# A fused attention and ternary feed-forward layer: transposes by DMA, the first bias added in PSUM, and a stepped read of the convolution tap

### Which function is being tuned?

```python
# one sample: x is [4096, 1024]
h = layernorm(x) * (1 + ca) + sa
x = x + ga * attn(h)          # in_proj 1024 -> 2080, causal convolution of 4 taps, cos/sin features,
                              # cumulative sums over the sequence, norm, silu gate, out_proj
h = layernorm(x) * (1 + cb) + sb
x = x + gb * ffn(h)

def act_quant(x):   # 8-bit, per row
    scale = 127.0 / clip(max(abs(x), -1), 1e-5)
    return clip(round(x * scale), -128, 127) / scale
def bitlinear(x, w, b):
    return act_quant(rmsnorm(x)) @ weight_quant(w).T + b      # ternary weights
def ffn(h):
    h = gelu(bitlinear(h, w1, b1), approximate=False)         # 1024 -> 4096
    return bitlinear(h, w2, b2)                               # 4096 -> 1024
```

### What does the change do?

In the attention stage the two activations that write `cv` and `cg` take their input through `dei` (a step of two) and write through `two` (two contiguous halves), where they read in order and wrote interleaved. The values written are the same.

In the feed-forward stage:

- The quantised tiles are turned by `dma_start_transpose` from SP's queue, SBUF to SBUF, 128x1024 for the first layer and 128x4096 for the second, one transfer each. VectorE takes the 1536 off in a second pass, in place, f16 to bf16, ahead of it. The transposes on TensorE, the PSUM tiles `psTT` and ScalarE's moves out of them are gone.
- `b1` is broadcast to all partitions once. VectorE multiplies each piece in PSUM by the row scale and adds the bias, in place; GELU reads it with no scale. The bias matmuls and the transposed inverse scale are gone.
- PSUM holds three pieces of 1024 columns in place of two, used in turn.
- VectorE's preparation of the next tile is cut into four parts, which go between the parts of the present tile, and its last operation on a tile comes one round later.

```diff
@@ attention stage, ScalarE (cg in the same way)
-                e.activation(out=cv_sb[b][:].rearrange("p (r j) -> p j r", r=2),
-                             in_=psZv[:].rearrange("p (j r) -> p j r", r=2),
+                e.activation(out=two(cv_sb[b][:]), in_=dei(psZv[:]),
                              func=AF.Identity, scale=wcv_sb[:, oc * 4 + 3:oc * 4 + 4],
                              bias=col(cbv_sb, oc)).then_inc(a_zv, 1)
@@ feed-forward stage
-            psTT = [SB.enter_context(nc.psum_tensor(f"psTT{i}", [128, 1024], F16))
-                    for i in range(2)]
-            b1_r = sb("b1_r", (1, FF), BF16, SB)
+            b1B = sb("b1B", (128, FF), BF16, SB)
-            psY = SB.enter_context(nc.psum_tensor("psH", [128, 2048], F32))
+            psY = SB.enter_context(nc.psum_tensor("psH", [128, 3 * D], F32))
@@ SP
+            def b_t1(e, u):
+                e.wait_ge(v_q1, u + 1)
+                if u:
+                    e.wait_ge(p_h, 4 * u)
+                    e.wait_ge(d_t2, 16 * (u - 1))
+                e.dma_start_transpose(out=q1f[:].rearrange("p (c r) -> p c r", c=8),
+                                      in_=q1h[:].bitcast(BF16)).then_inc(d_t1, 16)
+
+            def b_t2(e, u):
+                e.wait_ge(v_q2, u + 1)
+                if u:
+                    e.wait_ge(p_o, u)
+                e.wait_ge(d_t1, 16 * min(u + 2, NU))
+                e.dma_start_transpose(out=q2f[:].rearrange("p (c r) -> p c r", c=32),
+                                      in_=q2h[:].bitcast(BF16)).then_inc(d_t2, 16)
+
+                b_t1(e, 0)
+                for i in range(NU + 1):
+                    if i + 1 < NU:
+                        b_t1(e, i + 1)
+                    if i < NU:
+                        b_t2(e, i)
+                    if i:
+                        b_store(e, i - 1)
+                    if i and i - 1 + NXS < NU:
+                        b_load(e, i - 1 + NXS)
@@ VectorE
+            def slot(u, p):
+                k = (4 * u + p) % 3
+                return psY[:, k * D:(k + 1) * D]
+
+            def bv_q1(e, u):
...
+                e.tensor_scalar(out=q1h[:].bitcast(BF16), in0=q1h[:], scalar1=-1536.0,
+                                scalar2=None, op0=ALU.add)
+                e.drain().then_inc(v_q1, 1)
+
+            def bv_gin(e, u, p):
+                e.wait_ge(p_h, 4 * u + p + 1)
+                e.scalar_tensor_tensor(out=slot(u, p), in0=slot(u, p),
+                                       scalar=col(cB[u % 4], 13),
+                                       in1=b1B[:, p * D:(p + 1) * D],
+                                       op0=ALU.mult, op1=ALU.add)
+                e.drain().then_inc(v_gin, 1)
+
+            def bv_max(e, u, p):
+                e.wait_ge(a_g, 4 * u + p + 1)
+                e.reduce_max(out=col(cB[u % 4], 28 + p), in_=h_act[:, p * D:(p + 1) * D],
+                             axis=AX, apply_absolute_value=True)
@@ in bv_back, behind the first pass into q2h
+                e.drain().then_inc(v_hfree, 1)
+                for p in range(2):
+                    i = e.tensor_scalar(
+                        out=q2h[:, p * 2048:(p + 1) * 2048].bitcast(BF16),
+                        in0=q2h[:, p * 2048:(p + 1) * 2048],
+                        scalar1=-1536.0, scalar2=None, op0=ALU.add)
+                i.then_inc(v_q2, 1)
@@ VectorE's round i (bv_stats, bv_ln, bv_q1, bv_al1 are the parts of bv_front)
-                    if i + 1 < NU:
-                        bv_front(e, i + 1)
-                    if i < NU:
-                        bv_back(e, i)
-                    if i:
-                        bv_out(e, i - 1)
+                    if i >= 2:
+                        bv_out(e, i - 2)
+                    if nxt:
+                        bv_stats(e, i + 1)
+                    if i < NU:
+                        bv_gin(e, i, 0)
+                    if nxt:
+                        bv_ln(e, i + 1)
+                    if i < NU:
+                        bv_gin(e, i, 1)
+                        bv_max(e, i, 0)
+                    if nxt:
+                        bv_q1(e, i + 1)
+                    if i < NU:
+                        bv_gin(e, i, 2)
+                        bv_max(e, i, 1)
+                    if nxt:
+                        bv_al1(e, i + 1)
+                    if i < NU:
+                        bv_gin(e, i, 3)
+                        bv_max(e, i, 2)
+                        bv_max(e, i, 3)
+                        bv_back(e, i)
@@ ScalarE
             def ba_gelu(e, u, p):
-                e.wait_ge(p_h, 4 * u + p + 1)
+                e.wait_ge(v_gin, 4 * u + p + 1)
                 if p == 0 and u:
-                    e.wait_ge(v_q2, 2 * u)
+                    e.wait_ge(v_hfree, u)
                 e.activation(out=h_act[:, p * D:(p + 1) * D],
-                             in_=psY[:, (p % 2) * D:(p % 2) * D + D],
-                             func=AF.Gelu, scale=col(cB[u % 4], 13))
+                             in_=slot(u, p), func=AF.Gelu)
@@ TensorE
             def bp_w1(e, u, p):
                 if p == 0:
-                    e.wait_ge(a_t1, u + 1)
-                    e.wait_ge(a_ia, u + 1)
-                if 4 * u + p >= 2:
-                    e.wait_ge(a_g, 4 * u + p - 1)
+                    e.wait_ge(d_t1, 16 * (u + 1))
+                if 4 * u + p >= 3:
+                    e.wait_ge(a_g, 4 * u + p - 2)
...
-                    i = e.matmul(ph, iar[u % 2][0:1, :], b1_r[0:1, n0:n0 + 512],
-                                 start=False, stop=True)
@@ in bp_w2
-                    if nn == 0 and fc % 8 == 0:
-                        e.wait_ge(a_t2, 4 * u + fc // 8 + 1)
+                    if nn == 0 and fc == 0:
+                        e.wait_ge(d_t2, 16 * (u + 1))
```

More of the change, by code:

```diff
@@ L739, in aa_z @@
                 e.copy(out=zg_sb[b][:, 3:3 + T], in_=psZg[:])
-                e.activation(out=cg_sb[b][:].rearrange("p (r j) -> p j r", r=2),
-                             in_=psZg[:].rearrange("p (j r) -> p j r", r=2),
+                e.activation(out=two(cg_sb[b][:]), in_=dei(psZg[:]),
                              func=AF.Identity,
@@ L978, in build_nc @@
             gb_bf = sb("gb_bf", (128, D), BF16, SB)
-            b1_r = sb("b1_r", (1, FF), BF16, SB)
+            b1B = sb("b1B", (128, FF), BF16, SB)
             ones_f = sb("onesf", (128, 128), F32, SB)
-            psY = SB.enter_context(nc.psum_tensor("psH", [128, 2048], F32))
+            psY = SB.enter_context(nc.psum_tensor("psH", [128, 3 * D], F32))
             qc = sb("qc", (128, 32), F32, SB)
             cB = [sb(f"cB{i}", (128, 32), F32, SB) for i in range(4)]
-            iacol = [sb(f"iacol{i}", (128, 1), BF16, SB) for i in range(2)]
-            iar = [sb(f"iar{i}", (1, 128), BF16, SB) for i in range(2)]
             with contextlib.ExitStack() as SQ:
@@ L1007, in build_nc @@
             v_q1 = sem("v_q1")
-            v_ia = sem("v_ia")
+            v_gin = sem("v_gin")
             v_q2 = sem("v_q2")
+            v_hfree = sem("v_hfree")
             v_out = sem("v_out")
@@ L1012, in build_nc @@
             a_sq2 = sem("a_sq2")
-            a_t1 = sem("a_t1")
-            a_t2 = sem("a_t2")
-            a_ia = sem("a_ia")
+            d_t1 = sem("d_t1")
+            d_t2 = sem("d_t2")
             a_g = sem("a_g")
-            p_t1 = sem("p_t1")
-            p_t2 = sem("p_t2")
-            p_ia = sem("p_ia")
             p_h = sem("p_h")
@@ L1136, in b_gpsimd @@
                         .then_inc(d_b1, 16)
-                e.dma_start(out=b1_r[:], in_=ap["b1"]).then_inc(d_b1, 16)
+                e.dma_start(out=b1B[:], in_=ap["b1"].broadcast_to([128, FF])) \
+                    .then_inc(d_b1, 16)
                 e.dma_start(out=ones_f[:], in_=ap["ones_f"]).then_inc(d_b1, 16)
@@ L1191, in quant_scale, with bv_stats @@
                 e.drain()
-            def bv_front(e, u):
+            def slot(u, p):
+                k = (4 * u + p) % 3
+                return psY[:, k * D:(k + 1) * D]
+            def bv_stats(e, u):
                 x = xs[u % NXS]
@@ L1205, in bv_front, with bv_ln @@
                 rsqrt_col(e, c, 3, 2, 4, 5)
+            def bv_ln(e, u):
+                x = xs[u % NXS]
+                c = cB[u % 4]
                 if u:
@@ L1218, in bv_front, with bv_al1 @@
                 if u:
-                    e.wait_ge(p_t1, u)
+                    e.wait_ge(d_t1, 16 * u)
                 e.tensor_scalar(out=q1h[:], in0=hln[:], scalar1=col(c, 8),
                                 scalar2=1536.0, op0=ALU.mult, op1=ALU.add)
+                e.drain()
+                e.tensor_scalar(out=q1h[:].bitcast(BF16), in0=q1h[:], scalar1=-1536.0,
+                                scalar2=None, op0=ALU.add)
+                e.drain().then_inc(v_q1, 1)
+            def bv_al1(e, u):
+                x = xs[u % NXS]
+                c = cB[u % 4]
                 e.tensor_tensor(out=x[:], in0=x[:], in1=b2gbB[:], op=ALU.add)
```

(52 more changed lines are left out.)

### What does the profiler show before the change?

The page is one execution under the profiler, slowest core; times in us unless marked ns, Lnnn a source line. Parts: engine busy times, 40 slices in busy tenths (PEclk is TensorE's granted clock), DMA queues, the critical chain, the costliest instruction groups (busy, mean ns, idle before and its releaser), DMA issues.

```text
span 3160.2 us, 32417 instructions; the slowest of 8 cores (3129.2 to 3160.2 us)
## 1 busy us (share of the span) xinstructions
PE 2178.9 (69%) x9546; PEld 919.5 (29%) x9546; DVE 2120.9 (67%) x3081; ACT 1945.6 (62%) x1998; POOL 158.3 (5%) x410
## 2 busy tenths in 40 slices
PE   5745565665575666655666430159999999999999
PEld 0212222222232222222222210024444444444444
DVE  0248778877787777887787737686566565665663
ACT  0179887887888879878796514624544444445443
POOL 0001000010100100101011000000000000000000
PEclk8866677777686677777777665579999999999999
DMA  9600102002011020010100057201001000010000
GB/s 259 205 29 1 35 1 74 8 8 74 0 46 35 0 81 1 27 55 0 54 1 27 27 176 247 99 1 41 27 28 41 27 34 34 28 38 30 28 34 21
DMA packets 46171, 156.46 MB, mean 50 GB/s; under 512 B 5992, under 2 KB 6137, under 8 KB 41902
## 3 DMA queue, kind: packets, MB, share of 16 engines
q1 hardware_dynamic: 43054, 144.03, 13.7%
q0 software_dynamic: 2944, 10.36, 1.4%
HBM read 125.33 MB, written 33.57 MB: 50 GB/s over the span
## 4 chain that ended last, share of the span: by engine, by line
PE 45%; DVE 18%; ACT 13%; DVEq 7%; DMA 7%; issue 5%; ACTq 3%; SPq 2%; POOL 0%; POOLq 0%
PE psO L1400 14%; PE psH L1368 14%; DVE So L622 6%; DMA xmid<-xr 3%; DVEq L592 3%; PE psQ L907 3%; PE psH L1371 2%; DVE SC L611 2%; PE psTT L1386 2%; DVE cv L584 2%; PE psZv L870 2%; PE psR L283 2%; DVE psm L617 2%; DMA wst<-w1T 1%; ACT cg L740 1%
## 5 line engine op out<-in xcount | busy, mean ns | idle before, releaser
L1368 PE MATMUL psH<-w1q,q1f 128*128 128x512 bf16 x2048 | 489.7, 382 | 1.1 <-ACT iar L1304 1.1
L1400 PE MATMUL psO<-w2q,q2f 128*128 128x512 bf16 x2048 | 452.5, 379 | 0.0
L1312 ACT ACTIVATE h_act<-psH,cB 128x1024 bf16<-128x1024 f32 x128 | 142.8, 1116 | 394.0 <-PE psH L1371 393.7
L907 PE MATMUL psQ<-sq,gs_sb 128*32 128x512 bf16 x512 | 199.6, 560 | 221.2 <-ACT sq L787 221.2
L622 DVE TENSOR_TENSOR_SCAN So<-mask,psm 128x2063 bf16<-128x2063 bf16 x64 | 285.3, 4458 | 9.3 <-issue 0.5
L1400 PEld LDWEIGHTS psO<-w2q,q2f 128*128 128x128 bf16 x2048 | 196.6, 98 | 229.1
L898 PE MATMUL psYa<-SC,bd_sb 128*128 128x256 bf16 x512 | 87.6, 329 | 237.4 <-DVE SC L626 237.4
L1368 PEld LDWEIGHTS psH<-w1q,q1f 128*128 128x128 bf16 x2048 | 186.4, 98 | 222.8 <-issue 36.6
L749 ACT ACTIVATE tb<-phi 128x2048 f32<-128x2048 f32 x64 | 121.9, 1905 | 112.8 <-DVE phi L576 112.6
L870 PE MATMUL psZv<-hbf,win 128*128 128x512 bf16 x512 | 173.4, 500 | 14.9 <-ACT cs L724 12.7
L584 DVE SCALAR_TENSOR_TENSOR cv<-zv,wcv_sb,cv 128x512 f32<-128x512 f32 x192 | 144.1, 751 | 56.7 <-POOLq L479 47.2
(11 more groups left out here) (191 smaller groups left out, 3807.2 us busy)
## 6 DMA issues: line engine op xcount, KB each, us to landing
wmh<-wmod SPq DMA_DIRECT2D x16, 1536.0 KB, 25.3
x_sb<-x SPq DMA_DIRECT2D x32, 512.0 KB, 6.2
xr<-x SPq DMA_DIRECT2D x64, 256.0 KB, 2.9
xmid<-xr SPq DMA_DIRECT2D x64, 256.0 KB, 3.2
wst<-w1T SPq DMA_DIRECT2D x16, 1024.0 KB, 5.4
wst<-w2T SPq DMA_DIRECT2D x16, 1024.0 KB, 6.0
x_sb<-xmid SPq DMA_DIRECT2D x32, 512.0 KB, 3.2
out<-x_sb SPq DMA_DIRECT2D x32, 512.0 KB, 2.7
```

Of the source, the lines that this page charges most:

```text
L907: i = e.matmul(psQ[0:K, :], gs_sb[:, oc * K:(oc + 1) * K], sq[:, k * T:(k + 1) * T], start=(oc == 0 and k == 0), stop=(oc == 7 and k == 7))
L1312: e.activation(out=h_act[:, p * D:(p + 1) * D], in_=psY[:, (p % 2) * D:(p % 2) * D + D], func=AF.Gelu, scale=col(cB[u % 4], 13))
L1368: e.matmul(ph, q1f[:, fc * 128:(fc + 1) * 128], w1q[:, fc * FF + n0:fc * FF + n0 + 512], start=(fc == 0), stop=False)
L1400: i = e.matmul(ph, q2f[:, fc * 128:(fc + 1) * 128], w2q[:, fc * D + nn * 512:fc * D + (nn + 1) * 512], start=(fc == 0), stop=(fc == 31))
```

### What were the times without the change?

| | before |
|---|---|
| time, median of 3 runs | 3161.47 us (3158.08 to 3167.83) |
| profiled execution, its own time / span | 3161.71 us / 3160.2 us |
| cores, span | 3129.2 to 3160.2 us |
| TensorE busy | 2178.9 us (69%) |
| VectorE busy | 2120.9 us (67%) |
| ScalarE busy | 1945.6 us (62%) |
| DMA, mean over the span | 50 GB/s |

### What was predicted before the run?

TensorE was taken to bound the feed-forward stage, with ScalarE the busiest engine in attention. From 3161 us, 55 saved in feed-forward and 45 in attention gave 3060 us, range 2985 to 3165.

### What happened to the run time?

Change in run time: -1.0%.

The changed kernel takes 3129.86 us (median of 4 runs, 3126.78 to 3136.18); over the kernel before it (3164.51 us with a fourth run, of 3167.54 us, added to its three) that is a ratio of 0.9896 (95% interval 0.9871 to 0.992), 33 us less. Its profiled execution has a span of 3134.4 us, the cores 3093.7 to 3134.4.

The account below looks back on a forecast made before the run.

Parts of the forecast that it names:

- 55 forecast: Feed-forward stage: net saving of 55 us, about 70 us over 32 tiles with about 15 us given back.
- TensorE loses the bias rows and transposes, and 27.9 us a tile stay: Feed-forward stage: TensorE also loses the turned scale column; 128 matmuls stay, 32 taking 7.07 us, so 27.9 us a tile.
- The bound moves to VectorE: Feed-forward stage: the bound moves from TensorE to VectorE, at about 31.3 us a tile.
- VectorE's gaps are some 3 us, and a round takes 31.3 us with the new waits: Feed-forward stage: small dependent operations leave some 3 us of gaps, giving 30.5 to 31 us a tile, 31.3 with waits.
- the terms as written, 20.2, 7 and 3: VectorE per feed-forward tile: 20.2 us busy before, 7 us of added PSUM and quantising passes, some 3 us of gaps.
- The transposing transfer hides: Feed-forward stage: the 1 MB transfer, estimated at 8 us, hides behind 13.9 us of TensorE's first-layer work.
- the 25 us that were feared: Rival, feed-forward: many small pieces make the transfer 25 us, a tile 39 us, the kernel about 3290; chance of slower 0.16.
- The start and the exposed last transfer give back 15 us: Feed-forward stage: slower start and a whole transfer exposed between the last q2 and its matmuls cost about 15 us.
- 70 were forecast: Feed-forward stage: 32 tiles save about 70 us, before the losses at start and end.
- The stepped read saves 45 us: Attention stage: ScalarE's cv activation falls from 1263 to about 700 ns, 72 us of ScalarE, counted as 45 us.

### Why the direction was right and the gain three times too large

The kernel became 33 us faster, where 101 were forecast (3060 us). The main cause: the change moved the bound of the feed-forward stage from TensorE to VectorE, whose new chain is almost as long as TensorE's old one. A round, the time from one tile of 128 rows to the next, took 33.50 us before and takes 32.82 after. With the four bias passes of VectorE alone taken out, and b1 not added, a round took 27.63 us and the kernel 2971.4; with only a 1.3 us wait of VectorE taken away, and no work, a round took 31.43 us and the kernel 3092.2. Of the 68 us that are missing, 43 are in the feed-forward stage (12 gained, 55 forecast), about 18 to 20 in attention and 6.5 in the weight stage between them.

- "TensorE loses the bias rows and transposes, and 27.9 us a tile stay": right. When VectorE was relieved, the round was 27.63 us with TensorE busy 796 of 800 us. (The 7.07 us for 32 matmuls that the figure was taken from give 28.3.)
- "The bound moves to VectorE": right, shown by the same two runs.
- "VectorE's gaps are some 3 us, and a round takes 31.3 us with the new waits": this is the step that failed. The busy time was right, 26.9 us against 27.2 forecast (the pass over PSUM takes 1293 ns, the second q2 pass 1.30 us, the second q1 pass 0.43). The gaps are 5.9 us, where 31.3 leaves 4.1 for them; the terms as written, 20.2, 7 and 3, give 30.2 and not the 30.5 to 31 that the forecast went on with. In 19 rounds of each kernel, the gaps up to 0.6 us were already 3.7 us a round in the old kernel, and are 4.7 in the changed one. 1.3 us more is a wait for ScalarE's sum of squares, which stands behind the third GELU in ScalarE's order, and for which the forecast had no term of its own.
- The 1.0 us by which the short gaps grew is mostly this: eleven instructions a round, where there were five, come behind a drain and a wait on another engine or a transfer that is already fulfilled, and 0.14 to 0.19 us pass before each. A GELU that ends at 2600.32 us is waited for at 2603.43 us, and the maximum of its output begins 0.20 us later. The cut of the preparation into parts that alternate with the pieces, each piece with its own pass and maximum, made such waits. A fulfilled wait without a drain ahead left no gap.
- The Trainium skill ("VectorE: DVE Perf Modes", The DRAIN you can't avoid) says of a chain of eight copies that a semaphore after each costs nothing extra. Here the 0.14 to 0.19 us stand behind a drain that is followed by a wait on another engine's semaphore; behind a drain alone there are 0.07 to 0.08.
- "The transposing transfer hides": right. It takes 6.7 us from issue to landing, 8 were estimated. The changed kernel does move many small pieces (171880 DMA packets under 512 bytes, 5992 before), but the 25 us that were feared did not come. Made twice, the transfer left the round at 32.82 us and added 11.4 us to the kernel. The Trainium skill ("DMA: Bandwidth & Descriptors", Latency and other measured facts) gives 261 GB/s for DMA transposes with a non-contiguous middle dimension; as an estimate, 1.05 MB at that rate is 4.0 us, and the trace has 6.7, fixed cost and issue included.
- "The start and the exposed last transfer give back 15 us": right, 13.7. Counted on TensorE and as means over the cores, its first second-layer matmul comes 126.6 us after the last reduction of the weight stage, where it came after 119.2, so the start costs 7.4. The end, from the second layer before the last on, takes 37.3 us and took 31.0, so it costs 6.3; TensorE stands 7.0 us there for the last transfer. The 30 rounds between take 979.3 us and took 1005.0 (the last of them, with no stall of TensorE, takes 27.6): they gave 25.7 us where 70 were forecast.
- "The stepped read saves 45 us": it saved 25 to 27. With it alone, attention ended 27.0 us earlier. The activation fell from 1263 to about 790 ns (700 forecast), 60 us of ScalarE in all, but in one 800 us stretch ScalarE waited 28 us more for VectorE's `phi`. VectorE had been busy 642 us of that stretch and ScalarE 668, so the relieved engine was hardly ahead of the next.
- Not foreseen: the weight stage took 6.5 us longer. With the stepped read alone it took 2.8 us longer, so at least that much isn't due to the new broadcast of b1; the cause stays open.
In five of 25 rounds they took 3.6 us at full clock, and those rounds were no shorter (32.6 to 32.9 us). VectorE never waits for TensorE in that stretch.

### What carries over to other kernels?

When work is moved off the engine that is the bound, add up the receiving engine's whole round, with each wait on another engine as a term of its own, and not its busy time: 82% busy was already the bound here. Look at what stands ahead of a result in the other engine's order, since moving ScalarE's sum of squares ahead of one GELU was worth more (37.6 us) than the whole change (33 us). Before adding a pass to the new bound, ask whether it can stay with an engine that has slack: ScalarE idled 70% of this stage and had been applying the row scale for 0.09 us a piece (1116 ns with it, 1025 without), where VectorE's pass takes 1.29. No run here tried a split of scale and bias.

### What did the runs show of the hardware?

- VectorE: between two instructions with a drain between them 0.07 to 0.08 us passed. With a drain and a long fulfilled wait on another engine or a transfer it was 0.19 us behind 128x1024 instructions and 0.14 to 0.15 behind 128x1 ones. With the fulfilled wait and no drain there was no gap: the next instruction began 0.08 us before the end of the one ahead.
- A transposing transfer, bf16, SBUF to SBUF, took 3.1 us for 128x1024 and 6.7 us for 128x4096 from issue to landing, and the second occupied the issuing queue for 4.9 us. It moved as packets of about 250 bytes: made twice, it added 132096 packets and 33.6 MB. All transfers of the stage together, these included, moved 74 GB/s, against 32 before.
- ScalarE's 128x512 f32 activation out of PSUM took 1263 ns with its output alternating between two halves of a tile, 784 to 798 with the step of two on the read, and a plain copy took 569. The Trainium skill ("SBUF — State Buffer", Specifications (TRN2)) says that SBUF has lines of 16 bytes, that full bandwidth needs at least two hits per line, and that each change of line costs; the trace agrees in direction, with the alternating write the slowest of the three, but no run here shows that the lines are the reason.
- After 7 us without work TensorE took 16.2 us for the 64 matmuls of the last tile, and 13.98 us for the same work behind other matmuls.
